# Four attention heads per group in the first rows, and 16 head steps moved from the backward to the forward pass

**Profiler page.** One profiled execution on the slowest core, in us unless ns is written; L12 is line 12 of the kernel. 1 busy time (PEld: TensorE's weight loads), 2 busy tenths in 40 slices (PEclk: granted clock), 3 DMA queues, 4 the chain that ended last, 5 costly groups with the idle time before them and its releaser, 6 DMA issues.

```text
span 3372.4 us, 72069 instructions
## 1 busy us (share of the span) xinstructions
PE 3081.1 (91%) x23032; PEld 2761.7 (82%) x23032; DVE 2909.0 (86%) x3331; ACT 2910.3 (86%) x6357; POOL 2906.0 (86%) x1552
## 2 busy tenths in 40 slices
PE   8789999999999999899999999899998999998877
PEld 6578888888888888888888888888988888888765
DVE  2269998899888998889988998889988899898985
ACT  1189999899988999889998898889998899999994
POOL 0069998899888998889988998889988899899995
PEclk6689999999999999999999999999999999999999
DMA  4011111111111111111111111111111111111111
GB/s 175 0 45 44 49 44 48 42 51 49 42 49 47 48 47 43 48 47 49 45 47 43 50 49 41 50 41 51 48 42 49 47 48 47 41 46 45 55 48 27
DMA packets 163040, 162.62 MB, mean 48 GB/s; under 512 B 17610, under 2 KB 156874, under 8 KB 162644
## 3 DMA queue, kind: packets, MB, share of 16 engines
q1 hardware_dynamic: 162644, 157.69, 16.9%
HBM read 154.44 MB, written 3.18 MB: 47 GB/s over the span
## 4 chain that ended last, share of the span: by engine, by line
PE 37%; POOL 27%; issue 23%; DVE 6%; ACT 5%; POOLq 1%; DVEq 0%; DMA 0%; ACTq 0%; SPq 0%
POOL hst L411 20%; PE ps L1258 9%; PE ps L1242 9%; POOL uBT L424 5%; PE ps L1005 5%; DVE hst L904 3%; ACT dA L579 3%; PE ps L1077 3%; PE ps L1014 2%; PE ps L1240 2%; PE ps L1052 2%; POOL uBT L421 2%; ACT uBT L565 1%; PE ps L1061 1%; PE ps L1250 1%
## 5 line engine op out<-in xcount | busy, mean ns | idle before, releaser
L411 POOL TENSOR_TENSOR hst<-hst,C_sb 128x1024 f32<-128x1024 f32 x1024 | 2443.3, 2407 | 237.8 <-DVE hst L904 233.3
L904 DVE TENSOR_TENSOR_SCAN hst<-dA,ps 128x512 f32<-128x512 f32 x2048 | 2382.6, 1204 | 162.3 <-PE ps L1258 141.1
L579 ACT ACTIVATE dA<-dt,A 128x255 f32<-128x255 f32 x4096 | 1749.5, 502 | 23.5 <-DVE hst L904 23.3
L1258 PE MATMUL ps<-ident,hst 128*128 128x128 f32 x8192 | 1242.9, 275 | 59.5 <-POOL hst L411 58.5
L1242 PE MATMUL ps<-ident,uBT 128*128 128x128 f32 x7104 | 1091.3, 277 | 40.5 <-DVE hst L904 32.1
L565 ACT ACTIVATE uBT<-uT,BT 128x512 f32<-128x512 f32 x1376 | 937.5, 718 | 138.1 <-PE ps L1242 95.9
L1258 PEld LDWEIGHTS ps<-ident,hst 128*128 128x128 f32 x8192 | 959.7, 141 | 83.6 <-POOL hst L411 80.8
L1242 PEld LDWEIGHTS ps<-ident,uBT 128*128 128x128 f32 x7104 | 846.1, 143 | 184.3 <-DVE hst L904 62.6
L424 POOL TENSOR_TENSOR uBT<-uT,BT 128x512 f32<-128x512 f32 x400 | 423.3, 1058 | 2.7 <-PE ps L1242 1.7
L1240 PE MATMUL ps<-uBT,uT 128*128 128x128 f32 x2176 | 299.1, 282 | 51.9 <-DVE hst L904 31.4
L1240 PEld LDWEIGHTS ps<-uBT,uT 128*128 128x128 f32 x2176 | 272.4, 195 | 65.7 <-DVE hst L904 39.4
(11 more groups left out here) (146 smaller groups left out, 2265.3 us busy)
## 6 DMA issues: line engine op xcount, KB each, us to landing
C_sb<-c_dram SPq DMA_DIRECT2D x1024, 128.0 KB, 2.9
gate_l<-gate_rows_dram SPq DMA_DIRECT2D x16, 256.0 KB, 3.6
x_att<-in_x_dram SPq DMA_DIRECT2D x8, 256.0 KB, 3.1
w<-in_L_cond_W_dram SPq DMA_DIRECT2D x2, 1024.0 KB
out_dram<-x_glu SPq DMA_DIRECT2D x8, 256.0 KB, 3.2
wg<-in_L_cond_mlp_w_dram SPq DMA_DIRECT2D x3, 512.0 KB, 11.4
w_xp<-_L_cond_fwd_xproj_w_dram SPq DMA_DIRECT2D x1, 1280.0 KB, 12.3
w_xp<-_L_cond_bwd_xproj_w_dram SPq DMA_DIRECT2D x1, 1280.0 KB, 14.9
```

The source lines that it names most:

```text
L411: pool.tensor_tensor(h, h, C_sb[:, n % FED:n % FED + 1, :].to_broadcast([P, KI, NB]), ALU.mult).then_inc(hC_ready.sem, 1)
L579: done = act.activation(dA[:, n % NT, c, lo:hi], dt[:, d, c, lo:hi], ACT.Exp, scale=A[:, d, c, n:n + 1])
L904: dve.tensor_tensor_scan(pair(hst[:, n % NR]), pair(dA[:, n % NT]), ps[:, BANK_U + (2 * n + e) % (2 * NU), :][:, way], 0.0, ALU.mult, ALU. ...
L1258: last = pe.matmul(ps[:, BANK_Y + j, c * P:(c + 1) * P], hst[:, n % NR, c, j * P:(j + 1) * P], ident[:, :], start=False, stop=(n == NS - 1 ...
```

**Starting point.**

- time, median of 3: 3376.75 us
- profiled execution, its own time: 3374.16 us
- its span in the trace: 3372.4 us
- TensorE (PE) busy: 3081.1 us, 91%
- GpSimd (POOL) busy: 2906.0 us, 86%
- ScalarE (ACT) busy: 2910.3 us, 86%
- VectorE (DVE) busy: 2909.0 us, 86%
- L411, GpSimd's product with C, 1024 times: 2443.3 us, 2407 ns each
- L904, VectorE's scan, 2048 times: 2382.6 us, 1204 ns each
- chain that ended last: PE 37%, POOL 27%, issue 23%, DVE 6%, ACT 5%

**Reference program.**

```python
# layer 0: causal attention, 16 heads of 16 channels, 256 rows
scores = jnp.einsum('bhqd,bhkd->bhqk', q, k) * scale
scores = jnp.where(causal, scores, -jnp.inf)
attn = jax.nn.softmax(scores, axis=-1)
out = jnp.einsum('bhqk,bhkd->bhqd', attn, v) ...
x = x + gt_a * (out @ Wproj + bproj)
x = x + gt_m * (gelu(adaln(x) @ W1 + b1) @ W2 + b2)
# layer 1: 512 inner channels, 64 states per channel, forward and backward in time
dt = softplus(proj[..., :512] + dt_bias)
hst = hst * exp(dt_t * A) + (dt_t * x_t) * B_t          # scan over the 256 rows
y_t = einsum('bds,bs->bd', hst, C_t)
x = x + gate * (ssm(h, fwd) + flip(ssm(flip(h), bwd)))
x = x + gate * (silu(h @ w1) * (h @ w2) @ w3)
```

**Patch.** The first rows' heads go in groups of `NH[0] = 4` (4 groups, 21 steps), the second rows' stay in groups of 2 (8 groups, 37 steps). `probs` is packed as one row of 512 elements, each group fills a whole PSUM bank, and `nmax` and `rsum` have room for 4 heads. The first 16 steps of the second rows go into the forward pass. The side steps' bounds become 6 to 127 in the forward pass, and 2 to 120 in a backward pass with a next block.

```diff
-    STEPS = dict(norm=6, qkv=11, heads=37, proj=5, up=12, down=10, ins=12, dts=24, post=10, glu=17)
+    STEPS = dict(norm=6, qkv=11, heads0=21, heads1=37, proj=5, up=12, down=10, ins=12, dts=24, post=10, glu=17)
...
-    FIRST_HALF, LAST_HALF = 8, 120
+    FIRST_HALF, LAST_HALF, HEADS_BEFORE = 6, (127, 120), 16
...
-            first = has_next * (stage("first", "norm") + stage("first", "qkv") + stage("first", "heads"))
+            first = has_next * (stage("first", "norm") + stage("first", "qkv") + stage("first", "heads0") + stage("first", "heads1", 0, HEADS_BEFORE))
...
-        return stage("last", "post") + sum([stage("first", name) for name in ("heads", "proj", "norm", "up", "down", "norm", "ins", "dts")], [])
+        return (stage("first", "heads1", HEADS_BEFORE, STEPS["heads1"]) + stage("last", "post")
+                + sum([stage("first", name) for name in ("proj", "norm", "up", "down", "norm", "ins", "dts")], []))
...
-            start = FIRST_HALF
+            start = 2 if d == 1 and has_next else FIRST_HALF + 2 * d
+            end = LAST_HALF[d]
-            at, scale = float(start), (LAST_HALF - start - heads) / rest
+            at, scale = float(start), (end - start - heads) / rest
...
+        NH = (4, 2)
+        NG = H // NH[0] + H // NH[1]
+        groups = lambda ti: range(ti * H // NH[0], H // NH[0] + ti * H // NH[1])
+        heads_until = lambda g: min(g * NH[0], H) + max(g - H // NH[0], 0) * NH[1]
...
-                        for e in range(2):
-                            act.activation(probs[:, e, 0:keys], ps[:, BANK_P + g % 2, e * T:e * T + keys], ACT.Exp,
+                        for e in range(NH[ti]):
+                            act.activation(probs_row[:, e * keys:(e + 1) * keys], ps[:, BANK_P + g % 2, e * keys:(e + 1) * keys], ACT.Exp,
                                            bias=nmax[:, e:e + 1]).then_inc(probs_ready.sem, 1)
...
-                        dve.tensor_copy(probsT[:, 0:nk * 2 * P], ps[:, BANK_P + g % 2, 0:nk * 2 * P]).then_inc(probsT_ready.sem, 1)
+                        dve.tensor_copy(probsT[:, :], ps[:, BANK_P + g % 2, :]).then_inc(probsT_ready.sem, 1)
...
-                        dve.tensor_reduce(nmax[:, :], ps[:, BANK_P + g % 2, :].rearrange("p (e t) -> p e t", t=T)[:, :, 0:keys],
+                        dve.tensor_reduce(nmax[:, 0:nh], ps[:, BANK_P + g % 2, :].rearrange("p (e t) -> p e t", t=keys),
                                           AX.X, ALU.max, negate=True).then_inc(max_ready.sem, 1)
...
-                            pe.wait_ge(o_raw.sem, o_raw.at(b + 1, H // 2))
+                            pe.wait_ge(o_raw.sem, o_raw.at(b + 1, NG))
```

More of the change, by code:

```diff
@@ L59, in cond_transformer_mamba_kernel @@
     LIGHT, HEAVY, LONG, AMONG = 1.0, 2.0, 2.0, 1.0
-    STEPS = dict(norm=6, qkv=11, heads=37, proj=5, up=12, down=10, ins=12, dts=24, post=10, glu=17)
-    ROOM = dict(norm=[HEAVY, LIGHT, HEAVY, HEAVY, LIGHT, LIGHT], qkv=[HEAVY] * 10 + [LIGHT], heads=[LIGHT] * STEPS["heads"],
+    STEPS = dict(norm=6, qkv=11, heads0=21, heads1=37, proj=5, up=12, down=10, ins=12, dts=24, post=10, glu=17)
+    ROOM = dict(norm=[HEAVY, LIGHT, HEAVY, HEAVY, LIGHT, LIGHT], qkv=[HEAVY] * 10 + [LIGHT], heads0=[LIGHT] * STEPS["heads0"], heads1=[LIGHT] * STEPS["heads1"],
                 proj=[LIGHT, HEAVY, HEAVY, LIGHT, HEAVY], up=[HEAVY] * 8 + [LIGHT, LIGHT, LONG, LIGHT], down=[HEAVY] * 8 + [LIGHT, HEAVY],
@@ L104, in __init__ @@
             self.behind = [[] for i in range(2 * NS)]
-            start = FIRST_HALF
-            rest = sum(r for r, step in zip(rooms, self.steps) if step[1] != "heads")
-            heads = sum(step[1] == "heads" for step in self.steps) + 1
-            at, scale = float(start), (LAST_HALF - start - heads) / rest
+            start = 2 if d == 1 and has_next else FIRST_HALF + 2 * d
+            end = LAST_HALF[d]
+            rest = sum(r for r, step in zip(rooms, self.steps) if step[1][:5] != "heads")
+            heads = sum(step[1][:5] == "heads" for step in self.steps) + 1
+            at, scale = float(start), (end - start - heads) / rest
             for j, step in enumerate(self.steps):
-                if step[1] == "heads":
+                if step[1][:5] == "heads":
                     i = math.ceil(at)
@@ L209, in cond_transformer_mamba_kernel @@
         prime = sb("prime", [P, 6])
-        nmax = sb("nmax", [P, 2])
-        rsum = sb("rsum", [P, 2])
+        nmax = sb("nmax", [P, 4])
+        rsum = sb("rsum", [P, 4])
         xsT = sb("xsT", [P, KI, NB])
@@ L239, in cond_transformer_mamba_kernel @@
         gate_bias = C_sb[0:1, :, :]
+        probs_row = probs[:, :, :].rearrange("p a t -> p (a t)")
         channels = lambda t: t.rearrange("p (k n) -> p k n", n=NB)
@@ L263, in cond_transformer_mamba_kernel @@
         qkv_mm, q_ready, kv_ready = flow("qkv_mm", 10), flow("q_ready", 4), flow("kv_ready", 4 + 2 * TT)
-        NG = TT * H // 2
-        score_mm, max_ready, probs_ready = flow("score_mm", NG), flow("max_ready", NG), flow("probs_ready", 2 * NG)
+        NH = (4, 2)
+        NG = H // NH[0] + H // NH[1]
+        groups = lambda ti: range(ti * H // NH[0], H // NH[0] + ti * H // NH[1])
+        heads_until = lambda g: min(g * NH[0], H) + max(g - H // NH[0], 0) * NH[1]
+        score_mm, max_ready, probs_ready = flow("score_mm", NG), flow("max_ready", NG), flow("probs_ready", 2 * H)
         probsT_mm, probsT_ready, pv_mm, o_raw = flow("probsT_mm", NG), flow("probsT_ready", NG), flow("pv_mm", NG), flow("o_raw", NG)
@@ L375, in cond_transformer_mamba_kernel @@
         heads_at = STEPS["norm"] + STEPS["qkv"]
-        proj_at = heads_at + 2 * STEPS["heads"]
+        proj_at = heads_at + STEPS["heads0"] + STEPS["heads1"]
         heads_of = lambda k: raw_of(k).rearrange("p k (h e) -> p k h e", e=HD)
@@ L474, in heads @@
                 keys = P * (ti + 1)
[L475 to L478, removed]
+                for i in range(4 * len(groups(ti)) + 5):
+                    if i % 4 == 3 and i // 4 < len(groups(ti)):
+                        g = groups(ti)[i // 4]
                         act.wait_ge(max_ready.sem, max_ready.at(b, g + 1))
@@ L753, in heads @@
             def heads(b, ti):
-                keys, nk = P * (ti + 1), ti + 1
-                for i in range(STEPS["heads"]):
-                    if i % 4 == 3 and 1 <= i // 4 < 1 + H // 2:
+                keys, nk, nh, mine = P * (ti + 1), ti + 1, NH[ti], groups(ti)
+                for i in range(4 * len(mine) + 5):
+                    if i % 4 == 3 and 1 <= i // 4 < 1 + len(mine):
                         j = i // 4 - 1
-                        g = ti * H // 2 + j
+                        g, first_c = mine[j], j // 4 * nh
                         dve.wait_ge(pv_mm.sem, pv_mm.at(b, g + 1))
-                        heads_out = ps[:, BANK_P + g % 2, 0:2 * (HD + 1)].rearrange("p (a e) -> p a e", e=HD + 1)
-                        dve.reciprocal(rsum[:, :], heads_out[:, :, HD]).then_inc(rsum_ready.sem, 1)
+                        heads_out = ps[:, BANK_P + g % 2, 0:nh * (HD + 1)].rearrange("p (a e) -> p a e", e=HD + 1)
+                        dve.reciprocal(rsum[:, 0:nh], heads_out[:, :, HD]).then_inc(rsum_ready.sem, 1)
                         dve.wait_ge(rsum_ready.sem, rsum_ready.at(b, g + 1))
[L763 to L766, removed]
+                        dve.tensor_tensor(o_sb[:, ti, :].rearrange("p (a c e) -> p a c e", c=4, e=HD)[:, first_c:first_c + nh, j % 4, :],
+                                          heads_out[:, :, 0:HD], rsum[:, 0:nh].unsqueeze(2).to_broadcast([P, nh, HD]), ALU.mult).then_inc(o_raw.sem, 1)
+                    if i % 4 == 1 and 1 <= i // 4 < 1 + len(mine):
+                        g = mine[i // 4 - 1]
                         dve.wait_ge(probsT_mm.sem, probsT_mm.at(b, g + 1))
@@ L769, in heads @@
                             dve.wait_ge(pv_mm.sem, pv_mm.at(b, g))
-                        dve.tensor_copy(probsT[:, 0:nk * 2 * P], ps[:, BANK_P + g % 2, 0:nk * 2 * P]).then_inc(probsT_ready.sem, 1)
-                    if i % 4 == 1 and i // 4 < H // 2:
-                        g = ti * H // 2 + i // 4
+                        dve.tensor_copy(probsT[:, :], ps[:, BANK_P + g % 2, :]).then_inc(probsT_ready.sem, 1)
+                    if i % 4 == 1 and i // 4 < len(mine):
+                        g = mine[i // 4]
                         dve.wait_ge(score_mm.sem, score_mm.at(b, g + 1))
                         if g >= 1:
-                            dve.wait_ge(probs_ready.sem, probs_ready.at(b, 2 * g))
-                        dve.tensor_reduce(nmax[:, :], ps[:, BANK_P + g % 2, :].rearrange("p (e t) -> p e t", t=T)[:, :, 0:keys],
+                            dve.wait_ge(probs_ready.sem, probs_ready.at(b, heads_until(g)))
+                        dve.tensor_reduce(nmax[:, 0:nh], ps[:, BANK_P + g % 2, :].rearrange("p (e t) -> p e t", t=keys),
                                           AX.X, ALU.max, negate=True).then_inc(max_ready.sem, 1)
@@ L935, in _ @@
```

(42 more changed lines are left out.)

**Estimate beforehand.** GpSimd was taken to set the pace, losing time where side steps are dense. Seven blocks at 8 us (7 density, 1 VectorE) give 56 us, less 15 for turns, plus 4: 45 less, 3332 us (3298 to 3365).

**Outcome.** The edit saved 1.5% of the run time.

| | before | after |
|---|---|---|
| time, median | 3376.43 us (4 runs) | 3325.47 us (4 runs) |
| ratio of the times, 95% interval | | 0.9847 (0.9828 to 0.9867) |
| span of the profiled execution | 3372.4 us | 3323.6 us |
| TensorE instructions | 23032 | 23032 |
| VectorE busy, instructions | 2909.0 us, 3331 | 2893.5 us, 3203 |

What follows compares the result with a forecast made beforehand.

Steps and rivals of the forecast that it cites:

- GpSimd's wait for the scan in the dense stretches is what shrinks: Where heavier side steps lie, GpSimd's wait for VectorE's scan, 36.0 us in 400, should shrink, hardly the instructions' own durations.
- A forward pass shortens by 2 us, because its other steps get 83 half-steps instead of 74: Forward pass: losses of 15.3 of 125 us shrink by an eighth with the density of side steps, 2 us per block.
- A backward pass shortens by 4 us: Backward pass: half-steps for other steps grow from 74 to 96, losses shrink by a quarter, 4 us per block.
- The quiet half-steps at the end of the forward pass are filled at no cost, and thin out the rest: End of the forward pass: side steps fill half-steps where GpSimd is saturated anyway, helping raise the others' half-steps to 83.
- Groups of four save some 2.5 us of VectorE per block: First rows' heads: cheaper row maximum and copy, four fewer reciprocals and products; some 2.5 us of VectorE, perhaps 1 us of path.
- Some 2 us per block are lost at the turn: Turns of blocks, which head steps now cross: new stalls there, 15 us taken off the gain in all.
- 4 us come from the stretch ahead of the first pass: Ahead of the first pass: fewer head groups there add 4 us to the gain.

**Why the prediction came out right, and which of its steps did not.**

The forecast was 3332 us (3298 to 3365); it became 3325.47 us, 51 us less than before, where 45 were forecast. The direction and the size were right, the split over the passes was not. A pass over the 64 states is 128 half-steps, into which the plan lays the side steps: head steps of the next block's attention and the other steps. Lengths of passes are means over blocks 1 to 6, from one gate product of VectorE to the next unless said otherwise.

The main cause: the over-full backward pass was relieved, and GpSimd waits less in it (18.7 us idle per backward pass before, 11.3 after; 16.8 and 17.4 in the forward pass). 16 of its 37 head steps went to the forward pass, and the other 21 start at its half-step 2 instead of 8, ahead of the post steps. Its other steps got 96 half-steps instead of 74 (from 2 to 120 less 22, before from 8 to 120 less 38). The mean backward pass fell from 204.3 to 191.6 us, and the forward pass, which took the steps over, rose from 194.7 to 200.6 us. With groups of four but no step moved, the backward pass stayed at 205 us. Built up in steps, the groups of four alone gave 14 us, the move another 14, the early starts 20 and the later forward end at most 3; none of these is the gain by itself. The medians:

| kernel | time, us | forward, backward pass, us |
|---|---|---|
| before | 3376.4 | 194.7, 204.3 |
| groups of four alone | 3362.7 | 192.0, 205.5 |
| and 16 head steps moved, the other 21 ahead of the post steps | 3348.6 | 199.0, 196.8 |
| and start at 2 (backward) and 6 (forward) | 3328.3 | 200.4, 191.8 |
| and forward end at 127 (the changed kernel) | 3325.5 | 200.6, 191.6 |
| the changed kernel with groups of two (forward start 8) | 3383.1 | 210.2, 190.8 |
| the changed kernel with no step moved (backward start 8) | 3373.1 | 194.0, 205.0 |
| the changed kernel with backward start 8 | 3349.2 | 197.8, 197.7 |

Point by point:

- **GpSimd's wait for the scan in the dense stretches is what shrinks.** Right: its idle time ahead of the product with C fell from 237.8 to 196.1 us with the busy time unchanged (2443.3 and 2438.4 us). In four dense 24 us windows of a backward pass it went from 10.7 to 1.7 us.
- **A forward pass shortens by 2 us, because its other steps get 83 half-steps instead of 74.** This step failed. It became 6.0 us longer. I had counted 37 head steps before and after, as if they were alike. They are not: before, they hold all 16 heads of the first rows; after, these and about eight heads of the second rows, with twice the keys. TensorE's instructions in one forward window rose from 1426 to 1505. Counted from first scan to first scan, which leaves out the backward pass's early head steps, it became 4.1 us longer (195.8 to 199.9): the first 16 half-steps took 1.7 us more, the 96 in the middle 1.6 us less, and the last 16 took 4.0 us more. More half-steps did not make the forward pass shorter either: counted this way, it took 200.0 us with the moved steps and 74 half-steps for the others, 200.6 us with 76 and 199.9 us with 83.
- **A backward pass shortens by 4 us.** The direction was right, the term three times too small: 12.7 us (10.9 from first scan to first scan). The lengths follow the half-steps left to the other steps: 204.3 us with 74, with 90 half-steps 196.8 (side steps from 8 to 120 in both passes) and 197.7 (only the backward start put back to 8), 191.6 with 96. From 74 to 90 the head steps also fell from 37 to 21; from 90 to 96 only the start changed.
- **The quiet half-steps at the end of the forward pass are filled at no cost, and thin out the rest.** This step failed too. It took GpSimd's being busy all the time for room that costs nothing. The last 16 half-steps of a forward pass went from 19.0 to 23.0 us. VectorE had no free time there either: in one such stretch it was busy 18.86 of 18.97 us before, and 22.66 of 22.97 us after, so that its 3.8 us of added work came out as 4.0 us of time, and GpSimd came to wait. Half of the 4.0 us hangs on the later end: with it put back to 120 the stretch took 21.0 us, VectorE busy 20.92 of 21.04. The 96 half-steps ahead of it were 2.2 us longer then, so that the thinning out just paid for the filling. The passes kept their lengths (200.4 and 191.8 us), and the time was 3328.3 us, not told apart from 3325.5. What mattered was the other bound, whose part I had not separated: with the backward start put back to 8 the kernel took 3349.2 us.
- **Groups of four save some 2.5 us of VectorE per block.** The size was right: over eight blocks the row maximum, the copy, the reciprocal and the product went from 182.2 to 164.9 us, 2.2 us per block. The row maximum took 680 ns for 512 elements and 414 ns for 256 before, a slope of (680 - 414) / 256 = 1.04 ns per element, so that 148 of the 414 ns are a cost that each instruction has at any size. The Trainium skill has the same slope for VectorE ("Vector Engine (DVE) Microarchitecture Reference", section 5.2, 1.0417 ns per column); the trace agrees. The Trainium skill also says that larger operations can improve throughput if the engine is saturated ("Perfetto Trace Analysis", Optimizing Scalar/DVE Operations). Here VectorE was busy 86% of the span, and no run shows how much of the kernel's time the 2.2 us are worth. What I missed is the larger use: the groups set free 16 half-steps of the forward pass, and without them the move didn't pay. With groups of two and all the rest of the change but the forward start (8 instead of 6) the forward pass took 210.2 us and the kernel 3383.1 us, slower than before.
- **Some 2 us per block are lost at the turn.** The mechanism was right. Around the turn of one block GpSimd was idle for 4.9 of 24 us, where it had not been idle at all. The longest wait, 3.72 us, came about as VectorE's copy for a head group waited for transposes that stood behind 16 other matmuls in TensorE's program, and the next scans stood behind the copy. The 15 us for all turns were a guess; one turn was looked at, and it did not outweigh the gain.
- **4 us come from the stretch ahead of the first pass.** Not shown. GpSimd's one long wait there was 181.5 us before and 177.3 after, but 177.5 and 181.8 us in two kernels whose first stretch is the same (groups of four alone, and the changed kernel with side steps from 8 to 120 in both passes).

That 45 us came so near to 51 was luck in part, because errors cancelled: the forward pass was forecast 8 us per block too short (2 less against 6.0 more), the backward pass 8.7 us too long (4 less against 12.7 less). From first scan to first scan the two errors are 6.1 and 6.9 us.

With groups of four and no step moved, the bounds 6 to 127 in the forward pass made the kernel 10 us slower than the bounds 8 to 120 (3373.1 and 3362.7 us), and a forward pass 2.0 us longer. The filled end accounts for that: the last 16 half-steps took 23.2 instead of 20.6 us, with VectorE busy 22.77 of 23.18 and 20.42 of 20.58 us. The slower kernel's passes are from an execution 5 us above its median.

Open: what the forward start at 6 is worth by itself. The forward pass of the last block has the same work in all these kernels; it took 182.1 to 183.7 us in the four that start it at 8 and 184.9 to 186.7 us in the four that start it at 6, so it may well cost. Open too is how much came from the order alone, since the 21 head steps that stayed in the backward pass also went from behind the post steps to ahead of them, and no run changed only that.

**What to carry to other kernels.**

When side work is laid into the steps of a main loop, compare the loop's passes by length: the longer one pays for each step that it holds, and a step moved into the other may gain more there than it costs here: the move of 16 head steps (and of the other 21 to ahead of the post steps), with the bounds of before, made the backward pass 8.7 us shorter and the forward pass 7.0 us longer. Look also at what the other engines do where the pace-setting one is busy: 16 half-steps in which GpSimd never waited still grew by 4.0 us, because VectorE was full in them as well. Edits that come in one diff can depend on each other: here the move with the bounds, but without the wider groups, was a loss of 6 us, and the bounds were worth 23 us with the move, while the forward ones alone cost 10 us without it. So undo each in turn before you say which of them worked, and when you count steps, weigh what is in them.

**What the runs showed that I had not expected.**

- The same number of head steps isn't the same load: a forward pass with 37 of them went from 194.7 to 199.0 us with the bounds of before, once the first rows' heads lay in 16 steps fewer and four groups of 256 keys in their place.
- Six half-steps more at the start of the backward pass were worth more than seven at the end of the forward pass: 24 against at most some 3 us. The seven cost some 2 us where they lay, as VectorE was full there, and saved 2.2 us in the 96 half-steps ahead.
- Nearly the same work in 16 half-steps fewer was much faster: with the first rows' heads in 8 groups instead of 4 (and a start at 8 instead of 6) VectorE was busy 1.2 us more in a window of one pass, TensorE 5.8 us more with as many instructions, and the pass took 10 us more, as GpSimd was idle for 28.8 instead of 17.7 us. A group takes its four half-steps whether or not it fills them.
